# Groups of seven edge tiles instead of eight in a graph layer that gathers with two engines

**Profile.** One profiled execution on the slowest core, in us unless ns is written; L12 is line 12 of the kernel. 1 busy time (PEld: TensorE's weight loads), 2 busy tenths in 40 slices (PEclk: granted clock), 3 DMA queues, 4 the chain that ended last, 5 costly groups with the idle time before them and its releaser, 6 DMA issues.

```text
span 954.5 us, 20263 instructions
## 1 busy us (share of the span) xinstructions
PE 827.1 (87%) x6751; PEld 666.1 (70%) x6751; DVE 631.9 (66%) x1226; ACT 420.5 (44%) x1113; POOL 703.4 (74%) x742
## 2 busy tenths in 40 slices
PE   0478993999999999999999999998998999989984
PEld 0256882877877787778778778776776777777773
DVE  5995962676686668667666666666666667666751
ACT  4774551434444453344434443344344334434432
POOL 6675776777777777777777777777777777777773
PEclk9978996999999999999999999999999999999995
DMA  8424465333344344343443344443443444344321
GB/s 213 145 44 105 108 200 156 97 89 94 97 99 101 99 99 99 86 107 90 99 101 97 85 101 95 101 101 81 99 101 84 96 101 99 83 99 101 85 69 32
DMA packets 91513, 96.44 MB, mean 101 GB/s; under 512 B 46797, under 2 KB 65871, under 8 KB 90854
## 3 DMA queue, kind: packets, MB, share of 16 engines
q1 hardware_dynamic: 67470, 58.61, 22.4%
q0 software_dynamic: 23424, 35.98, 18.0%
q10 hardware_dynamic: 598, 1.60, 0.8%
HBM read 88.90 MB, written 7.22 MB: 101 GB/s over the span
## 4 chain that ended last, share of the span: by engine, by line
POOL 50%; issue 21%; PE 20%; DVE 5%; ACT 2%; DMA 1%; POOLq 1%; SPq 0%; DVEq 0%
POOL hsrc L455 50%; PE row_ps L1121 15%; PE win_ps L1088 3%; DVE choose L838 1%; DMA xk<-x 1%; DVE stats L718 1%; PE row_ps L1043 1%; DVE table L786 0%; PE tr_ps L1143 0%; ACT sums L587 0%; ACT hk L542 0%; ACT hk L538 0%; DVE e_stats L736 0%; DMA hsrc<-h_rows,idx 0%; DMA idx<-src 0%
## 5 line engine op out<-in xcount | busy, mean ns | idle before, releaser
L455 POOL DMA_INDIRECT hsrc<-h_rows,idx x707 | 677.8, 959 | 228.7 <-issue 214.4
L1121 PE MATMUL row_ps<-table,choose 128*128 128x288 bf16 x4851 | 636.0, 293 | 53.5 <-DVE choose L838 53.2
L1121 PEld LDWEIGHTS row_ps<-table,choose 128*128 128x128 bf16 x4851 | 481.4, 100 | 188.2 <-DVE choose L838 55.9
L838 DVE TENSOR_TENSOR choose<-col_ids,const_ps 128x3200 bf16<-128x3200 bf16 x198 | 349.4, 1786 | 72.7 <-PE row_ps L1121 66.8
L558 ACT ACTIVATE msg<-msg 128x768 f32<-128x768 f32 x103 | 86.8, 843 | 482.6 <-DVE msg L869 482.6
L549 ACT ACTIVATE pick<-node_id,less_rel 128x80 f32<-128x80 f32 x830 | 219.0, 346 | 0.0
L869 DVE TENSOR_TENSOR msg<-msg,hsrc 128x192 f32<-128x192 f32 x400 | 117.0, 354 | 127.8 <-DMA hsrc<-h_rows,idx 123.7
L1088 PE MATMUL win_ps<-pick,msg 128*96 128x80 f32 x1660 | 161.7, 251 | 27.2 <-ACT msg L558 24.5
L1088 PEld LDWEIGHTS win_ps<-pick,msg 128*96 128x96 f32 x1660 | 154.9, 168 | 39.4 <-issue 33.9
L553 ACT ACTIVATE pick<-pick 128x640 f32<-128x640 f32 x104 | 76.5, 736 | 3.3
L913 DVE SCALAR_TENSOR_TENSOR hk<-y_ps,xk 128x192 f32 (+1 forms) x23 | 8.2, 357 | 62.9 <-PE y_ps L1150 62.9
(11 more groups left out here) (123 smaller groups left out, 150.9 us busy)
## 6 DMA issues: line engine op xcount, KB each, us to landing
msg<-edge_attr SPq DMA_DIRECT2D x103, 336.0 KB
hsrc<-h_rows,idx POOLq DMA_INDIRECT x707, 2.5
src_all<-src SPq DMA_DIRECT2D x99, 64.0 KB, 3.0
msg<-edge_attr SPq DMA_DIRECT2D x103, 48.0 KB
xh_rows<-xk SPq DMA_DIRECT2D x1, 2352.0 KB
xk<-xh_rows SPq DMA_DIRECT2D x1, 2304.0 KB
out<-hk SPq DMA_DIRECT2D x24, 96.0 KB
idx<-src SPq DMA_DIRECT2D x103, 3.5 KB
```

What stands on the lines that cost most here:

```text
L455: nc.gpsimd.indirect_dma_start(out=hsrc_s[:, j * D:(j + 1) * D], out_offset=None, in_=h_rows, in_offset=bass.IndirectOffsetOnAxis(ap=idx_s ...
L838: nc.vector.tensor_tensor(choose[:, k0:k1, :], col_ids[:, k0:k1, :], src_ps.unsqueeze(1).broadcast_to([P, k1 - k0, P]), ALU.is_equal).then ...
L1121: last = nc.tensor.matmul(row_ps[s % 2][:, 0:PARTS * D], choose[:, k, :], table[:, k, :, :].rearrange("p c d -> p (c d)"), start=(k == 0), ...
```

**Old kernel.**

| | busy, us | share of the span | instructions |
|---|---|---|---|
| PE (TensorE matmul) | 827.1 | 87% | 6751 |
| DVE (VectorE) | 631.9 | 66% | 1226 |
| ACT (ScalarE) | 420.5 | 44% | 1113 |
| POOL (GpSimd) | 703.4 | 74% | 742 |

**Reference program.**

```python
# N = 6250 nodes, D = 96, E = 106250 edges sorted by dst, float32
h = jnp.maximum(_layernorm(x, axis=-1), 0.0)
msg = jax.nn.relu(h[src] + edge_attr)
aggr = jax.ops.segment_sum(msg, dst, num_segments=N)
y = jax.nn.relu((h + aggr) @ W1 + b1) @ W2 + b2
return x + h + jax.nn.relu(y)
```

**Change tried.** The group shrinks from eight tiles to seven: six gathered by GpSimd, one fetched by TensorE. That gives 118 whole groups, a rest of 4 tiles and a tail of 10 edges, 29 rounds. The one-hot of the destinations has 64 columns instead of 80. LAG goes from 3 to 6, so that the blocks of the dense layers start three rounds later and one block is left for the end instead of two. In VectorE's order the fifth group is summed before the third window and the tail are added; a block is finished after the next round's first group; and the wait for the reload of x + h (`xh_in`) stands at that place instead of ahead of the loop. With LAG = 6, a VectorE loop over rounds 3 to 5 comes ahead of the one with the dense blocks.

```diff
@@ -32,7 +32,7 @@
     P = 128
     EPS = 1e-5
 
-    EG = 8
+    EG = 7
     GE = EG * P
     PG = EG - 1
     GPE = PG * P
@@ -43,7 +43,7 @@
     TE = E - E1
     NG = NF + 1
     assert 0 < TE <= P and NG <= P and PG <= 2 * RT < 2 * PG
-    WIN = 80
+    WIN = 64
     NS = 4
     FIRST = 0
     ROUNDS = (NG - 1) // NS
@@ -70,7 +70,7 @@
     XB = 10
     XG = 5
     XR = FR + 1
-    LAG = 3
+    LAG = 6
     EARLY = ROUNDS - LAG
     AJ = 8
     assert XG == -(-(-(-N // P)) // XB) and XG <= NS + 1 and LAG >= XR
@@ -750,7 +750,7 @@
                 dve.wait_ge(attr_in[s], 32)
                 dve.wait_ge(e_scaled[s], 1)
                 for j in range(0, EG, ADD):
-                    part = slice(j * D, (j + ADD) * D)
+                    part = slice(j * D, min(j + ADD, EG) * D)
                     last = nc.vector.scalar_tensor_tensor(msg[s][:, part], hsrc[s][:, part], 0.0, msg[s][:, part],
                                                           ALU.max, ALU.add)
                 last.then_inc(summed[s], 1)
@@ -839,7 +839,7 @@
                         choose[:, k0:k1, :], col_ids[:, k0:k1, :],
                         src_ps.unsqueeze(1).broadcast_to([P, k1 - k0, P]), ALU.is_equal).then_inc(chosen[b], 1)
 
-            def group(g, s, rnd, last=False):
+            def group(g, s, rnd, last=False, adds=True):
 
                 fetches = not last and (not isinstance(g, int) or g >= FG)
                 if not last and (not isinstance(g, int) or FG <= g + 1 < NF):
@@ -865,11 +865,11 @@
                 else:
                     dve.wait_ge(gathered[s], landed(s, rnd))
                     for j in range(0, EG, ADD):
-                        part = slice(j * D, (j + ADD) * D)
+                        part = slice(j * D, min(j + ADD, EG) * D)
                         added_up = nc.vector.tensor_tensor(msg[s][:, part], msg[s][:, part], hsrc[s][:, part],
                                                            ALU.add)
                     added_up.then_inc(summed[s], 1)
-                if rnd is not FIRST:
+                if rnd is not FIRST and adds:
                     add_window(g - 1, (s - 1) % NS, rnd if s > 0 else rnd - 1)
 
             def add_window(g, s, rnd):
@@ -892,7 +892,7 @@
                 group(g, g, FIRST)
             for j in range(HA, NH):
                 copy_h(j)
-            for g in range(NS - 1):
+            for g in range(NS - 2):
                 add_window(g, g, FIRST)
 
             nc.vector.tensor_scalar(t_pick[:, :], node_id[0:TE, :], tail_relT[:, 0:1], None, ALU.is_equal
@@ -900,6 +900,21 @@
             dve.wait_ge(t_attr_in, 16)
             dve.wait_ge(t_gathered, 16)
             nc.vector.tensor_tensor(t_msg[:, :], t_msg[:, :], t_hsrc[:, :], ALU.add).then_inc(t_summed, 1)
+
+            def finish_block(j, k, nth):
+
+                dve.wait_ge(y2_ready, nth)
+                nc.vector.scalar_tensor_tensor(
+                    hm[:, bass.ds(j, 1), :].rearrange("p j d -> p (j d)"), y_ps[k][:, 0:BC * D], 0.0,
+                    xm[:, bass.ds(j, 1), :].rearrange("p j d -> p (j d)"), ALU.max, ALU.add).then_inc(out_ready, 1)
+
+            def finish_tail(nth):
+                dve.wait_ge(y2_ready, nth)
+                nc.vector.scalar_tensor_tensor(out_t[0:NT, :], y_ps[NJ % 2][0:NT, 0:D], 0.0, xt[0:NT, :],
+                                               ALU.max, ALU.add).then_inc(out_ready, 1)
+
+            group(NS, 0, 1, adds=False)
+            add_window(NS - 2, NS - 2, FIRST)
             first = dve.value_load(bases[0:1, NG:NG + 1], min_val=0, max_val=N - 1)
             dve.wait_ge(t_multiplied, 1)
             dve.wait_ge(added[NS - 2], 1)
@@ -907,20 +922,10 @@
                                     y_ps[0][0:D, 0:WIN], ALU.add).then_inc(t_added, 1)
             dve.wait_ge(t_added, 1)
 
-            def finish_block(j, k, nth):
-
-                dve.wait_ge(y2_ready, nth)
-                nc.vector.scalar_tensor_tensor(
-                    hm[:, bass.ds(j, 1), :].rearrange("p j d -> p (j d)"), y_ps[k][:, 0:BC * D], 0.0,
-                    xm[:, bass.ds(j, 1), :].rearrange("p j d -> p (j d)"), ALU.max, ALU.add).then_inc(out_ready, 1)
-
-            def finish_tail(nth):
-                dve.wait_ge(y2_ready, nth)
-                nc.vector.scalar_tensor_tensor(out_t[0:NT, :], y_ps[NJ % 2][0:NT, 0:D], 0.0, xt[0:NT, :],
-                                               ALU.max, ALU.add).then_inc(out_ready, 1)
-
+            add_window(NS - 1, NS - 1, FIRST)
             for g in range(NS, XR * NS):
-                group(g, g % NS, g // NS)
+                if g > NS:
+                    group(g, g % NS, g // NS)
                 n = g - NS
                 if n < XG:
                     part = slice(n * XB * D, min((n + 1) * XB, TK) * D)
@@ -933,13 +938,15 @@
                     for s in range(NS):
                         group(i * NS + s, s, i)
 
-            dve.wait_ge(xh_in, 32)
             dve.wait_ge(h_stored, 32)
+            group(LAG * NS, 0, LAG)
             with dve.Fori(LAG, ROUNDS) as i:
-                for s in range(NS):
+                for s in range(1, NS):
                     group(i * NS + s, s, i)
+                group(i * NS + NS, 0, i + 1)
+                dve.wait_ge(xh_in, 32)
                 finish_block(i - LAG, 0, i - (LAG - 1))
-            for s in range(PEELED):
+            for s in range(1, PEELED):
                 group(ROUNDS * NS + s, s, ROUNDS, last=s == PEELED - 1)
             add_window(NG - 1, PEELED - 1, ROUNDS)
             dve.wait_ge(bases_ready, 1)
```

More of the change, by code:

```diff
@@ L902, in _ @@
             nc.vector.tensor_tensor(t_msg[:, :], t_msg[:, :], t_hsrc[:, :], ALU.add).then_inc(t_summed, 1)
[L903 to L908, removed]
             def finish_block(j, k, nth):
@@ L920, in finish_tail @@
                                                ALU.max, ALU.add).then_inc(out_ready, 1)
+            group(NS, 0, 1, adds=False)
+            add_window(NS - 2, NS - 2, FIRST)
+            first = dve.value_load(bases[0:1, NG:NG + 1], min_val=0, max_val=N - 1)
+            dve.wait_ge(t_multiplied, 1)
+            dve.wait_ge(added[NS - 2], 1)
+            nc.vector.tensor_tensor(sums[:, bass.ds(first, WIN)], sums[:, bass.ds(first, WIN)],
+                                    y_ps[0][0:D, 0:WIN], ALU.add).then_inc(t_added, 1)
+            dve.wait_ge(t_added, 1)
+            add_window(NS - 1, NS - 1, FIRST)
             for g in range(NS, XR * NS):
-                group(g, g % NS, g // NS)
+                if g > NS:
+                    group(g, g % NS, g // NS)
                 n = g - NS
```

**Outcome.** Run time went down by 1.4%.

The changed kernel takes 940.57 us (median of 4 runs, 939.09 to 941.73) against 953.79 us before (4 runs beside it): ratio 0.9859, 95% interval 0.9841 to 0.9877. The forecast was 935 us in 926 to 949. The profiled execution took 940.65 us, its span is 938.8 us, 15.7 us shorter than before; the execution profiled before, at 956.35 us, lies 2.6 us above the median of its runs, so the two traces show a little more gain than the times do.

A forecast was written before the change was run, and what follows sets the result against it. The prediction took GpSimd's queue of indirect gathers to bound the kernel: 954 - 15 (fewer gathers) - 4 (stops) - 1 (one block fewer at the end) = 934, plus 1 for evenly matched engines, so 935 us, range 926 to 949.

The forecast's parts named there:

- GpSimd's queue sets the pace, and narrowly: Per seven-tile group, GpSimd needs 7.5 us for six gathers; TensorE needs 7.5, or about 7.3 if 64 columns shorten the window.
- seven-tile groups bring TensorE level with GpSimd: 15 more fetches by TensorE bring it level with GpSimd; 1 us added for two engines so evenly matched.
- the way to a slower end: TensorE keeps its 2.0 us wait per round, needs 8.0 us a group, ends near 990 us; slower by over 0.2%: 0.08.
- its 2 us wait after each block: TensorE's 2.0 us wait per round for the late choice after a finished block; finishing the block a group later should remove it.
- 12 gathers fewer, 15 us off the path: GpSimd's gather queue, line 455: 707 gathers become 695, 12 x 1.28 = 15 us off the path that sets the end.
- about 4 of 10 us of stops given back: GpSimd's queue stops of 6.5 us and 3.3 us: summing early and moving the x + h wait give back about 4 us.
- the stop near 85 us: GpSimd's queue stands 6.5 us for indices freed by the fifth group's late sum; summing early should give part of it back.
- Ending with one block instead of two: At the kernel's end, one dense block fewer is left over, worth about 1 us.
- The hope that 64 columns shorten the window: TensorE's time per seven-tile group would be about 7.3 us instead of 7.5 if 64 columns shorten the window.

**Why the prediction was right, and where its sum was not.**

**Main cause.** The new order of VectorE's work makes the kernel faster. With groups of eight tiles and 80 columns as before, and the new order alone, the kernel took 941.39 us (ratio 0.9871, interval 0.9854 to 0.9887), as fast as the whole change at 940.57 us (0.9859, 0.9841 to 0.9877). With eight tiles it works by taking away stops of GpSimd's gather queue: all 707 gathers were still there, but the stops for indices fell from 11.6 to 0.6 us, and the queue's busy and idle time together from 906.5 to 890.2 us. Behind that stands TensorE, whose fetches waited 53.2 us for VectorE's one-hot matrix before and 10.6 us with the new order. In the changed kernel this wait is 6.4 us, and the time won there goes into 15 more fetches; the queue's stops are not gone, 11.2 us.

**Right: GpSimd's queue sets the pace, and narrowly.** The prediction held that seven-tile groups bring TensorE level with GpSimd. With one gather a group left out, some 141 us of queue time, the changed kernel took 922.54 us, only 18 us less, and TensorE then held 93% of the chain that ended last. With TensorE's fetch cut from 49 to 40 matmuls it took 932.13 us and GpSimd held 65%. So either engine limits the changed kernel within some 20 us of the other. What the prediction left out is the start: TensorE's first window is at 66.7 us, and with four groups of 7.16 us, 28.6 us a round before the dense layers start, against GpSimd's 30.4 it needs until 242 us to catch up.

**Right: without the late finish seven tiles lose time.** The prediction named, as the way to a slower end, that TensorE keeps its 2 us wait after each block, needs 8.0 us a group, and ends near 990 us. With the block finished right after its round the changed kernel took 984.09 us in its one run, slower than the 953.8 us before. TensorE's round was 32.2 us there on average, 8.0 us a group, against about 30.4 us in the changed kernel.

**Wrong: where the gain comes from.** The prediction took the gain to be fewer gathers, with a little from the order. The step that failed is the pair "12 gathers fewer, 15 us off the path" and "about 4 of 10 us of stops given back". The traces of the two kernels alone seem to confirm the first: from its first gather to its last the queue ran 905.0 us before and 890.5 after, 14.5 less, with its stops as long as ever. The kernel with the new order and all its gathers shows what they hide: the kernel before had two reserves of the same size, 12 gathers of 1.25 us, and some 16 us of stops and slow gathers. The new order alone spent the second. Going to seven tiles on top then took away 15.0 us of gathers, and put nearly all of it back: against eight tiles with the new order, the queue's stops for indices went from 0.6 to 11.2 us, and its gathers, at 962 ns on average instead of 951, cost 695 x 0.011 = 8 us more. With eight it ran 888.6 us from the first gather to the last. The reason is TensorE: with eight tiles and the new order GpSimd set the pace from 113.7 us on, with seven TensorE, at 7.16 us a group, held the chain until 242 us. With TensorE's fetch cut from 49 to 40 matmuls the seven-tile kernel took 932.13 us, 9.3 us under eight tiles with the new order, so slack on TensorE is what was missing. Seven tiles with none of the new order were not run; with the late finish alone taken back they took 984.09 us, so by themselves they are more likely a loss than 15 us of gain. That the forecast came within 6 us is in part luck: it priced one reserve, the other was spent, and the two are of one size.

**Why the stop near 85 us stayed.** The prediction had it shrink because the fifth group is summed earlier. TensorE did begin its second fetch 6.2 us earlier, but the queue, with one gather less in each of four groups and in the group ahead, had filled its buffers 4.7 us earlier too (five gathers, 6.3 us, less a new stop of 2.1 us at 56 us), and stood 6.09 us instead of 6.52. The size of this stop also goes with the clock granted to TensorE around its first fetch: in three eight-tile kernels that do the same up to there it was 3.42, 6.52 and 7.21 us, at a granted clock of 1.00, 0.80 and 0.79 of 2.4 GHz from 70 to 80 us.

**The three pieces overlap.** On the kernel before, the early sum alone gave 947.01 us (ratio 0.9938), the moved wait alone 945.21 us (0.9915), the late finish alone 950.40 us (0.9967). The three single gains add up to 1.8% and give 1.3% together, a difference little larger than their intervals. The moved wait is worth most, more than the 3.3 us stop of the queue behind the halt: VectorE's halt of 18.75 us left TensorE idle for 16.1 us, and the fetch behind it took 8.67 instead of 6.17 us. While TensorE stood idle, from 150 to 160 us, the granted clock was 0.50 of 2.4 GHz, the lower level of 1.2 GHz, and over 150 to 200 us it was 0.81; with the wait moved it was 0.97 there, in the changed kernel 1.00. TensorE thus came out of the halt behind, and the queue stood another 0.5 and 1.6 us, at 176 and 205 us; with the wait moved these two stops are gone. How much of the rest is the shorter early stop of that execution, 3.1 us, is open.

**Sizes.** Ending with one block instead of two was put at 1 us: from the end of the last gather to the end of the span it was 12.4 us before and 11.4 after. The hope that 64 columns shorten the window was empty: 14 matmuls of 64 columns took 1.32 us, 94 ns each, and 16 of 80 columns had taken 1.51 us, also 94 ns each. Of the 5.6 us by which 935 us was too low, some 4 are the stops that the prediction expected back and that stayed; the rest is not assigned.

**What to carry to other kernels.**

When two changes remove reserves of the same queue, price each with the other already made: here fewer gathers or fewer stops are each worth some 15 us on paper, and both together gave 13. A queue that seems full can still be shortened by finding the few early stops that an in-order engine elsewhere causes; here moving one wait behind work that does not need it gave 0.85%. Shifting work to a second engine pays only as far as that engine has slack to catch up after a late start.

**What the hardware showed that was not expected.**

The moving columns of the small float32 window do not set its time: per matmul 1.16 / 14 = 83 ns after and 1.35 / 16 = 84 ns before, taken as window-to-window time less the 6.00 us that the chain gives the fetch. Both have 96 stationary columns. The Trainium skill, page "TensorE: Matmul & The Clock Gate", section "LDWEIGHTS (loading the stationary operand)", puts a weight load at its columns divided by 1.2 in ns, by estimate 80 ns for 96; the spacing of 83 to 84 ns lies just above that. The trace's own records of these loads last 167 ns on average, twice the estimate, each overlapping the next, so it bears out the spacing alone, and no run changed the stationary columns.

A gather takes 0.94 to 0.95 us as a rule, but 1.0 to 2.0 us in some places: the one at 95.27 us of the changed kernel took 1.80 us while VectorE added x + h (94.91 to 96.06 us). Of the 61 gathers of the changed kernel that took over 1.0 us, 58 overlap one of VectorE's two-input additions in time; but 143 of the other 634 do so too and are not slow. The Trainium skill, page "GPSIMD Engine Reference", section "8. Key points", says that GpSimd shares its SBUF interfaces with VectorE and that VectorE's instructions with two SBUF inputs contend with it. The trace fits this, with up to 0.9 us a gather in the changed kernel and 1.1 us in the kernel before (2.03 us, at 103.02 us), but no run here took the additions away, so the cause is not shown.
